# Normalising products with the reciprocal deviation as a broadcast second tensor, in a conv, attention and mixture-of-experts block on one Trainium2 core

## The chip, the cores and the metric

The kernel runs on one core of one Trainium2 chip. The metric is the device time of one execution in microseconds (us). Three executions of the kernel before took 849.36, 851.09 and 851.72 us, with a median of 851.09 us. Five engines work side by side: TensorE (PE, with its weight loads listed apart as PEld), VectorE (DVE), ScalarE (ACT), GpSimd (POOL) and SyncE (SP), which issues the DMAs here. Each engine runs its own instructions in order, and semaphores tie the engines together.

## The reference, cut to what matters

The input is 8 images of 256 channels by 16 x 16 positions. A convolutional block with two window attentions comes first; its output is then taken as 256 tokens of 256 channels for each image. Three layer norms follow in this later half: one ahead of the block's MLP, one ahead of a causal attention with 16 heads, and one ahead of a mixture of 8 experts of which the two best are weighed.

```python
t = out.reshape(B, C, HW * HW).transpose(0, 2, 1)
mu = t.mean(-1, keepdims=True)
var = ((t - mu) ** 2).mean(-1, keepdims=True)
tn = (t - mu) / jnp.sqrt(var + EPS) * n3_w + n3_b
h = jax.nn.gelu(tn @ fc1_w.T + fc1_b, approximate=False)
t = t + (h @ fc2_w.T + fc2_b)
...
t = _to_tokens(x)
t = t + _L1_attn_ref(_ln_t(t), L1_attn_w_qkv, L1_attn_w_out)
t = t + _L1_ffn_ref(_ln_t(t), L1_ffn_gate_w, L1_ffn_expert_w)
```

## The kernel before

The program has three parts, one after the other: `prepare` (weights), `windows` (the convolutional block with its window attentions, up to about 375 us of the profiled execution) and `images` (the rest: the MLP, the causal attention and the experts, image by image). The change lies in `images` alone.

Every engine walks the same list of steps, made by `image_order()`: first the MLP steps of all images with the attention of the first ones filled in, then one slot of some 45 us per image, in which steps of four images stand beside each other. The list is fixed, so an instruction that waits holds back everything behind it on its engine.

The token tiles are [128 partitions, 2, 256] in fp32: 128 tokens on the partitions, 2 tiles of them, 256 channels along the free dimension. A layer norm of one image runs over three engines:

- DVE, `statistics`: two `bn_stats` (L1230) and two `bn_aggr` (L1235) leave mean and variance in `mv`.
- POOL, `deviation`: adds epsilon (L1179) and raises to the power -0.5 (L1182); the result is `rstd`, one number per token.
- DVE, `normalise`: for each of the two token tiles, (x - mean) * rstd into `tn` (L1242). The three norms are MLP (`tn_mlp`, source `t1`), QKV (`tn_qkv`, source `z`) and MOE (`tn_moe`, source `t3`). With 8 images that makes 24 pairs, 48 instructions.
- PE then transposes `tn` to channels (`to_channels`, L910), ACT takes its fp16 high part (L1086 or L1106 to L1109), DVE the low part (L1248, L1262), and the products of `split_products` (L214) follow.

POOL has other work in the same list: `split` (L1209) forms the low part `e2l` of the attention weights, 1536 elements per partition from two SBUF tiles; `widen` (L1195), `mlp_base` (L1189), `stack` (L1199) and `rotated_low` (L1203) do likewise for other tiles. All of them read tiles in SBUF, and so does `normalise`: its source, its mean and its deviation all lie in SBUF. `expert` (L1396) on DVE is a scalar_tensor_tensor with one input in PSUM and one in SBUF; `load` (L1253) on DVE is a tensor_tensor with both inputs in SBUF.

`shifts` takes the row maxima `mx` of the attention, rounds them to bf16 (`mxh`, L1311) and forms the rests (L1313, L1315), once per image. A similar `normalise` in `windows` (L668) is not touched.

Of the kernel before, what the change touches and what calls it, by code (L numbers as in the profile page):

```python
# [6 lines left out]
B, C, HW = 8, 256, 16  # L7
TOK = HW * HW
P = 128
# [193 lines left out]
def freed(eng, semaphore, value):  # L203

    if not (isinstance(value, int) and value <= 0):
        eng.wait_ge(semaphore, value)
# [569 lines left out]
def images(nc, a, out, k):  # L776
# [4 lines left out]
    f32, f16, ALU, ACT, AX, ds = k["f32"], k["f16"], k["ALU"], k["ACT"], k["AX"], k["ds"]  # L781
# [17 lines left out]
    with ExitStack() as own:  # L799
        def pair(name, shape, dt=f32):  # L800
            return [sb(own, f"{name}{p}", shape, dt) for p in R2]

        def one(name, shape, dt=f32):
            return sb(own, name, shape, dt)
# [4 lines left out]
        tn = {MLP: pair("tn_mlp", [P, TILES, C]), QKV: [one("tn_qkv", [P, TILES, C])] * 2,  # L809
              MOE: [one("tn_moe", [P, TILES, C])] * 2}  # L810
        st = [one(f"st2{m}", [P, 2, 6]) for m in range(3)]
        mv = [one(f"mv2{m}", [P, B, 2, 2]) for m in range(3)]
        rstd = [one(f"rstd2{m}", [P, B, 2]) for m in range(3)]
# [13 lines left out]
        mx, mxh = pair("mx2", [P, TILES, L1H]), one("mx2h", [P, TILES, L1H], bf16)  # L827
# [396 lines left out]
        def _(dve):  # L1224
# [14 lines left out]
            def normalise(c, m, src):  # L1239
                dve.wait_ge(ln["rstd"][m], c + 1)  # L1240
                for t in range(TILES):
                    last = nc.vector.tensor_scalar(tn[m][c % 2][:, t, :], src[:, t, :], mv[m][:, c, t, 0:1],  # L1242
                                                   rstd[m][:, c, t:t + 1], ALU.subtract, ALU.mult)
                last.then_inc(ln["norm"][m], 1)

            def low_part(c, m, src, high_done, done):
# [8 lines left out]
            def mlp_normalise(c):  # L1255
                freed(dve, ln["tr"][MLP], c - 1)
                normalise(c, MLP, t1[c % IN_MLP])
# [14 lines left out]
            def qkv_normalise(c):  # L1272
                freed(dve, ln["tr"][QKV], c)
                normalise(c, QKV, tokens_of(c))
# [32 lines left out]
            def shifts(c):  # L1307

                freed(dve, shift_tr, c)
                dve.wait_ge(max2, (c + 1) * GROUPS * 3)  # L1310
                nc.vector.tensor_copy(mxh[:], mx[c % 2][:]).then_inc(mx_step, 1)  # L1311
                dve.wait_ge(mx_step, c * 3 + 1)
                nc.vector.tensor_tensor(mxs[:, :, 1, :], mx[c % 2][:], mxh[:], ALU.subtract).then_inc(mx_step, 1)  # L1313
                dve.wait_ge(mx_step, c * 3 + 2)
                nc.vector.tensor_tensor(mxs[:, :, 0, :], mx[c % 2][:], mxs[:, :, 1, :], ALU.subtract)\  # L1315
                    .then_inc(mx_step, 1)
# [34 lines left out]
            def norm_channels(c):  # L1351
                normalise(c, MOE, t3)
# [49 lines left out]
            for h in range(HALVES):  # L1402
# [10 lines left out]
                 "mlp_low": mlp_low, "narrow": narrow, "statistics": statistics(QKV, tokens_of, t2_done),  # L1413
                 "qkv_normalise": qkv_normalise, "qkv_low": qkv_low,
                 "rotate": rotate, "values": values, "maxima": maxima, "shifts": shifts, "shift_rows": shift_rows,
                 "weigh": weigh, "out_split": out_split, "out_project": out_project,
                 "moe_statistics": statistics(MOE, lambda c: t3, t3_done), "norm_channels": norm_channels,
# [96 lines left out]
```

## Time and profile before

| what | value |
|---|---|
| three timed executions | 849.36, 851.09, 851.72 us |
| profiled execution: its own time | 854.95 us |
| profiled execution: span from first to last instruction | 853.1 us |
| PE busy | 664.2 us (78%) |
| DVE busy | 547.8 us (64%), 1150 instructions |
| ACT busy | 303.2 us (36%) |
| POOL busy | 199.7 us (23%), 144 instructions |
| mean granted TensorE clock | 0.870 |

The profiled execution took 854.95 us by the device's clock, 1.85 us more than its span; it lies 3.9 us above the median of the three timed ones. Busy shares are means over three parts with different limits. No engine is busy throughout, so the time is set by a chain of instructions that passes from engine to engine.

### The profile page before, as it was taken

What the parts mean: (1) busy time and instruction counts of PE and PEld (TensorE: products, weight loads), DVE (VectorE), ACT (ScalarE), POOL (GpSimd) and SP (SyncE); (2) the same over time, 40 slices, a digit from 0 to 9 for tenths busy, and PEclk for the clock granted to TensorE, in tenths of its full rate; (3) what the DMA queues carried; (4) which work ended last, traced back from release to release, by engine and by line L of the source; (5) the groups of instructions that cost most, each with busy time, mean ns of one, the idle gap of its engine ahead of it and who ended that gap; (6) DMA issues with size and microseconds to landing.
All of it is one profiled execution on the core that took longest, in us unless ns stands there. A gap on an engine that the chain in (4) does not pass through costs nothing.

```text
span 853.1 us, 20069 instructions
## 1 busy us (share of the span) xinstructions
PE 664.2 (78%) x8800; PEld 555.7 (65%) x8800; DVE 547.8 (64%) x1150; ACT 303.2 (36%) x462; POOL 199.7 (23%) x144
## 2 busy tenths in 40 slices
PE   5446697988989797757777677787878787979786
PEld 4446586877778686645666455666767676868575
DVE  2276778787686877325664555766768685757455
ACT  3243433433433443117643152414142333323330
POOL 0000000000000000013663443433516161524140
PEclk8567899999999998886888795988989898989798
DMA  5120301011010000001312204030312212040000
GB/s 192 50 70 2 110 15 47 8 41 36 13 36 2 2 3 2 1 26 50 75 34 29 49 15 62 2 63 2 58 19 43 34 39 38 26 63 2 13 14 13
DMA packets 28264, 29.77 MB, mean 35 GB/s; under 512 B 1936, under 2 KB 22544, under 8 KB 28048
## 3 DMA queue, kind: packets, MB, share of 16 engines
q1 hardware_dynamic: 28176, 28.49, 14.4%
q8 instruction: 69, 1.13, 0.6%
q14 instruction: 19, 0.16, 0.1%
HBM read 22.19 MB, written 6.29 MB: 33 GB/s over the span
## 4 chain that ended last, share of the span: by engine, by line
PE 33%; DVE 14%; ACT 2%; issue 2%; POOL 2%; DMA 1%; SPq 0%; DVEq 0%; POOLq 0%; ACTq 0%
PE ps L214 19%; DVE tn_moe L1242 3%; DVE mx L1303 3%; PE ps L910 3%; PE ps L999 2%; PE ps L1025 2%; PE ps L1028 2%; DVE tn_qkv L1242 2%; DVE acc L1396 1%; PE ps L1031 1%; PE ps L1047 1%; DVE tn_mlp L1242 1%; PE ps L1002 1%; DMA ks<-rope_scratch 1%; DVE st L1230 1%
## 5 line engine op out<-in xcount | busy, mean ns | idle before, releaser
L1209 POOL TENSOR_TENSOR e2l<-prob,e2h 128x1536 f16<-128x1536 f32 x32 | 98.9, 3100 | 79.9 <-ACT e2h L1151 79.9
L214 PE MATMUL ps<-secondh,ch_moe 128*128 128x256 f16 (+1 forms) x320 | 85.4, 276 | 3.4 <-DVE cl_moe L1248 3.4
L214 PE MATMUL ps<-secondh,cl_moe 128*128 128x256 f16 (+1 forms) x320 | 85.7, 275 | 0.0
L214 PE MATMUL ps<-secondl,ch_moe 128*128 128x256 f16 (+1 forms) x320 | 85.6, 274 | 0.0
L1303 DVE TENSOR_REDUCE mx<-ps 128x2 f32<-128x512 f32 (+1 forms) x96 | 65.7, 685 | 28.3 <-PE ps L1002 27.9
L214 PE MATMUL ps<-yh,wconvh 128*128 128x256 f16 x288 | 80.9, 281 | 3.3 <-DVE yl L755 3.3
L214 PE MATMUL ps<-yh,wconvl 128*128 128x256 f16 x288 | 80.8, 281 | 0.0
L214 PE MATMUL ps<-yl,wconvh 128*128 128x256 f16 x288 | 80.5, 279 | 0.0
L1396 DVE SCALAR_TENSOR_TENSOR acc<-ps,gate,acc 128x256 f32<-128x256 f32 x112 | 49.0, 479 | 31.8 <-PE ps L214 31.0
L1145 ACT ACTIVATE prob<-ps 128x1536 f32<-128x1536 f32 x32 | 46.4, 1450 | 54.7 <-PE ps L1031 39.5
L999 PE MATMUL ps<-ks,qs 80*128 80x128 f16 (+1 forms) x256 | 40.9, 265 | 30.6 <-DVE mx L1303 29.6
L635 POOL TENSOR_TENSOR rstd<-mv,eps 128x4 f32<-128x4 f32 x8 | 1.6, 199 | 266.0 <-DVE mv L660 266.0
L1151 ACT ACTIVATE e2h<-prob 128x1536 f16<-128x1536 f32 x32 | 46.6, 1479 | 14.2 <-PE ps L1047 14.0
L1086 ACT ACTIVATE ch_moe<-ps 128x512 f16<-128x512 f32 x16 | 9.6, 597 | 117.8 <-PE ps L910 117.8
L999 PEld LDWEIGHTS ps<-ks,qs 80*128 80x128 f16 x256 | 20.0, 102 | 42.0 <-DVE mx L1303 37.6
L1025 PE MATMUL ps<-qs,ks 80*128 80x256 f16 (+1 forms) x256 | 43.3, 278 | 2.2 <-ACT prob L1145 1.6
L1028 PE MATMUL ps<-shift,headb 128*128 128x256 bf16 (+1 forms) x256 | 43.0, 276 | 0.0
L587 ACT ACTIVATE prob<-prob 128x1024 f32<-128x1024 f32 x16 | 16.9, 1058 | 61.6 <-DVE prob L708 60.9
L214 PEld LDWEIGHTS ps<-secondh,ch_moe 128*128 128x128 f16 x320 | 32.6, 104 | 9.4 <-issue 3.2
L494 PE MATMUL ps<-cst,prob 128*128 128x128 f32 x128 | 21.5, 330 | 21.4 <-ACT prob L587 21.4
L214 PEld LDWEIGHTS ps<-secondh,cl_moe 128*128 128x128 f16 x320 | 32.3, 103 | 7.8 <-issue 1.7
L1179 POOL TENSOR_TENSOR rstd<-mv,eps 128x2 f32<-128x2 f32 x24 | 4.8, 198 | 137.2 <-DVE mv L1235 137.2
(214 smaller groups left out, 2146.4 us busy)
## 6 DMA issues: line engine op xcount, KB each, us to landing
weights_stage<-in_second SPq DMA_DIRECT2D x6, 684.0 KB, 4.6
qs<-rope_scratch SPq DMA_DIRECT2D x48, 64.0 KB
ks<-rope_scratch SPq DMA_DIRECT2D x48, 64.0 KB
weights_stage<-in_wconv SPq DMA_DIRECT2D x6, 384.0 KB, 3.5
xw<-in_xw SPq DMA_DIRECT2D x8, 256.0 KB, 2.7
xc<-in_xc SPq DMA_DIRECT2D x8, 256.0 KB, 2.6
rope_scratch<-rh SPq DMA_DIRECT2D x8, 256.0 KB, 2.3
rope_scratch<-rl SPq DMA_DIRECT2D x8, 256.0 KB, 2.3
```

The costliest lines, as they stand in the source:

```text
L214: last = nc.tensor.matmul(out_ap, lhs[x], rhs[w], start=done == 0, stop=done == n - 1)
L494: last = nc.tensor.transpose(psum[p][:, c0:c0 + P], prob[:, c0:c0 + P], ident)
L910: last = nc.tensor.transpose(out_bank[:, h * TOK + t * P:h * TOK + (t + 1) * P], src[:, t, h * P:(h + 1) * P], ident)
L999: nc.tensor.matmul(to[:, m * keys:(m + 1) * keys], qs[p][:, gr * GH + h, q0:q0 + P], ks[p][:, gr * GH + h, 0:keys], start=m == 0, stop=False)
L1025: nc.tensor.matmul(to[:, n * width:(n + 1) * width], ks[p][:, gr * GH + h, k0:k0 + P], qs[p][:, gr * GH + h, q0:TOK], start=n == 0, stop=F ...
L1028: nc.tensor.matmul(to[:, n * width:(n + 1) * width], headb[:, gr * GH + h, :], shift[p][:, q0:TOK], start=False, stop=False)
L1145: nc.scalar.activation(prob[n % 2][:], bank(0, 0, 3), ACT.Exp, scale=SOFTMAX_SCALE).then_inc(exp2, 1)
L1151: nc.scalar.activation(eh[n % 2][:], prob[n % 2][:], ACT.Copy).then_inc(e2_hi, 1)
L1209: nc.gpsimd.tensor_tensor(el[n % 2][:], prob[n % 2][:], eh[n % 2][:], ALU.subtract).then_inc(e2_lo, 1)
L1242: last = nc.vector.tensor_scalar(tn[m][c % 2][:, t, :], src[:, t, :], mv[m][:, c, t, 0:1], rstd[m][:, c, t:t + 1], ALU.subtract, ALU.mult)
L1303: nc.vector.tensor_reduce(mx[c % 2][:, q0 // P, h0:h0 + len(heads)], bank(1, 1).rearrange("p (h m) -> p h m", m=keys), op=ALU.max, axis=AX ...
L1396: nc.vector.scalar_tensor_tensor(acc[c % 2][:, t, :], back_bank(e)[:, t * C:(t + 1) * C], gate[:, t, e:e + 1], (t3 if e == 0 else acc[c % ...
```

## The change

In `normalise` the two-scalar instruction tensor_scalar becomes a scalar_tensor_tensor: the mean stays a per-partition scalar, and the reciprocal deviation, one number per partition, becomes a second tensor input of [128, 256], with a step of zero along the free dimension. The value computed is the same. In `shifts` the rounding copy becomes a tensor_tensor, the maximum of `mx` with itself. The instructions keep their places on every engine; the DVE has as many as before, and PE, ACT, POOL and SP are untouched. Lines behind L1242 move down by one.

```diff
             def normalise(c, m, src):
                 dve.wait_ge(ln["rstd"][m], c + 1)
                 for t in range(TILES):
-                    last = nc.vector.tensor_scalar(tn[m][c % 2][:, t, :], src[:, t, :], mv[m][:, c, t, 0:1],
-                                                   rstd[m][:, c, t:t + 1], ALU.subtract, ALU.mult)
+                    last = nc.vector.scalar_tensor_tensor(tn[m][c % 2][:, t, :], src[:, t, :], mv[m][:, c, t, 0:1],
+                                                          rstd[m][:, c, t:t + 1].to_broadcast([P, C]),
+                                                          ALU.subtract, ALU.mult)
                 last.then_inc(ln["norm"][m], 1)
...
                 dve.wait_ge(max2, (c + 1) * GROUPS * 3)
-                nc.vector.tensor_copy(mxh[:], mx[c % 2][:]).then_inc(mx_step, 1)
+                nc.vector.tensor_tensor(mxh[:], mx[c % 2][:], mx[c % 2][:], ALU.max).then_inc(mx_step, 1)
```

## Rows read from the trace of the kernel before

**Rows 1.** The page's chain that ended last: its shares by line.

```profile
PE ps L214 19%; DVE tn_moe L1242 3%; DVE mx L1303 3%; PE ps L910 3%; PE ps L999 2%; PE ps L1025 2%; PE ps L1028 2%; DVE tn_qkv L1242 2%; DVE acc L1396 1%; PE ps L1031 1%; PE ps L1047 1%; DVE tn_mlp L1242 1%; PE ps L1002 1%; DMA ks<-rope_scratch 1%; DVE st L1230 1%
```

**Rows 2.** Groups by form, DVE: the changed products; busy us, mean ns of one.

```profile
L1242 DVE TENSOR_SCALAR tn_moe<-t,mv,rstd 128x256 f32<-128x256 f32 x16 | 24.2, 1555 | 2.2 <-POOL rstd L1182 2.2
L1242 DVE TENSOR_SCALAR tn_qkv<-z,mv,rstd 128x256 f32<-128x256 f32 x16 | 18.1, 1168 | 0.1
L1242 DVE TENSOR_SCALAR tn_mlp<-t,mv,rstd 128x256 f32<-128x256 f32 x16 | 13.7, 898 | 1.1 <-POOL rstd L1182 1.1
```

**Rows 3.** Timeline at 582 us, POOL, DVE, PE: start us, us, instruction, idle before.

```profile
582.12 0.71 POOL L1182 TENSOR_TENSOR rstd<-rstd,half 128x2 f32<-128x2 f32 x1
582.79 3.09 POOL L1209 TENSOR_TENSOR e2l<-prob,e2h 128x1536 f16<-128x1536 f32 x1
582.86 3.50 DVE L1242 TENSOR_SCALAR tn_moe<-t,mv,rstd 128x256 f32<-128x256 f32 x2
586.41 1.11 PE L910 MATMUL ps<-cst,tn_moe 128*128 128x128 f32 x4 [4.72 <-DVE tn_moe L1242]
```

**Rows 4.** Timeline at 719 us: the first product of such a pair, and POOL.

```profile
718.90 3.09 POOL L1209 TENSOR_TENSOR e2l<-prob,e2h 128x1536 f16<-128x1536 f32 x1
718.96 3.17 DVE L1242 TENSOR_SCALAR tn_moe<-t,mv,rstd 128x256 f32<-128x256 f32 x1
```

**Rows 5.** Timeline at 425 us: a pair that meets two POOL instructions.

```profile
424.49 2.13 POOL L1195 TENSOR_TENSOR hl<-wide,hh 128x1024 f16<-128x1024 f32 x1 [4.73 <-ACT hh L1119]
425.72 2.32 DVE L1242 TENSOR_SCALAR tn_mlp<-t,mv,rstd 128x256 f32<-128x256 f32 x2
426.58 1.31 POOL L1189 TENSOR_TENSOR t<-t,fc2b 128x512 f32<-128x512 f32 x1
```

**Rows 6.** L1253, two inputs in SBUF: ns min/median/max, then the timeline at 400 us.

```profile
L1253 DVE TENSOR_TENSOR xc<-xc,relu x8: 678/688/1672, 381.4 to 428.0; 128x512 f32<-128x512 f32 x8
...
399.56 2.13 POOL L1195 TENSOR_TENSOR hl<-wide,hh 128x1024 f16<-128x1024 f32 x1 [5.73 <-ACT hh L1119]
400.57 1.67 DVE L1253 TENSOR_TENSOR xc<-xc,relu 128x512 f32<-128x512 f32 x1 [5.08 <-ACT relu L1092]
401.64 1.72 POOL L1189 TENSOR_TENSOR t<-t,fc2b 128x512 f32<-128x512 f32 x1
407.03 1.67 DVE L1253 TENSOR_TENSOR xc<-xc,relu 128x512 f32<-128x512 f32 x1 [1.05 <-ACT relu L1092]
```

**Rows 7.** Timeline at 547 us: a DVE pair with one SBUF input, under POOL.

```profile
547.54 6.17 POOL L1209 TENSOR_TENSOR e2l<-prob,e2h 128x1536 f16<-128x1536 f32 x2 [8.10 <-ACT e2h L1151]
552.09 0.88 DVE L1396 SCALAR_TENSOR_TENSOR acc<-ps,gate,acc 128x256 f32<-128x256 f32 x2 [0.62 <-PE ps L214]
```

**Rows 8.** Groups by form, DVE: durations of related instructions; busy us, mean ns of one.

```profile
L668 DVE TENSOR_SCALAR xn<-xw,mv,rstd 128x256 f32<-128x256 f32 x16 | 5.9, 410 | 9.9 <-POOL rstd L637 9.9
L668 DVE TENSOR_SCALAR xn<-ps,mv,rstd 128x256 f32<-128x256 f32 x16 | 7.9, 537 | 0.0
L1396 DVE SCALAR_TENSOR_TENSOR acc<-ps,gate,acc 128x256 f32<-128x256 f32 x112 | 49.0, 479 | 31.8 <-PE ps L214 31.0
L747 DVE SCALAR_TENSOR_TENSOR y<-ps,ybias 128x256 f32<-128x256 f32 x16 | 6.0, 417 | 4.6 <-PE ps L214 4.6
L762 DVE SCALAR_TENSOR_TENSOR wconvl<-weights_stage,wconvh 128x768 f16<-128x768 f32 x6 | 5.6, 954 | 6.9 <-ACT wconvh L616 6.9
L762 DVE SCALAR_TENSOR_TENSOR secondl<-weights_stage,secondh 128x1368 f16<-128x1368 f32 x6 | 9.5, 1583 | 2.1 <-ACT secondh L616 2.1
L1311 DVE CAST mx2h<-mx 128x32 bf16<-128x32 f32 x8 | 1.4, 172 | 0.0
L1313 DVE TENSOR_TENSOR mx2s<-mx,mx2h 128x32 f32<-128x32 f32 x8 | 1.5, 192 | 0.3
```

**Rows 9.** The chain in order of time: first and last piece of L1242, of 21 pairs.

```profile
386.49 0.42 DVE tn_mlp L1242
...
833.51 0.75 DVE tn_moe L1242 x2
```

## The prediction

> **What bounds the kernel now.** I began with the chain of waits on the page [rows 1], since no engine is busy throughout. PE's products (L214) hold the largest share, but L1242, the line that is changed, stands in it three times, with 3%, 2% and 1% of the span. That is a lot for a subtract and a multiply on 256 elements. The groups by form say why [rows 2]: the 48 instructions took 24.2 + 18.1 + 13.7 = 56.0 us, with means of 1555, 1168 and 898 ns, while the same form in the windows part takes 410 ns [rows 8]. At 410 ns the 48 would take 19.7 us. Some 36 us are therefore waiting inside the instructions, and the view of waits cannot show that, because the instruction has already begun.
>
> The timeline shows what it waits for. At 582 us POOL finishes the deviation (582.12 + 0.71) and goes straight on to e2l, which runs from 582.79 to 585.88. The DVE pair starts at 582.86 and takes 3.50 us, to 586.36; PE has been idle for 4.72 us when it gets the tile at 586.41 [rows 3]. At 719 us the first of such a pair can be seen alone [rows 4]: it ends at 722.13, which is 0.14 us after POOL's end at 721.99. So the instruction starts, stands still until POOL is done, and then needs 0.14 us for its 256 elements. The second of the pair adds 0.33 us (3.50 - 3.17). Where POOL has two instructions waiting, they alternate with the pair [rows 5]: the first product waits for POOL's end at 426.62, POOL's next runs to 427.89, and the second product ends at 428.04.
>
> An instruction with one input in SBUF does not do this: L1396 takes 0.88 us a pair at 552.09, in the middle of 6.17 us of e2l [rows 7]. The question of the change is on which side the new form falls.
>
> **The new form under POOL.** It is a scalar_tensor_tensor with two tensor inputs in SBUF, x and the broadcast deviation. No row shows such a broadcast input beside a busy POOL. The nearest row is L1253, two dense SBUF inputs [rows 6]: 688 ns in the median, but 1.67 us at 400.57, where POOL held on until 401.69. It ended at 402.24, 0.55 us after POOL. A second of the eight, at 407.03 us, took 1.67 us as well. So two SBUF inputs wait for POOL just as the old form does; what differs is the stretch after it, 0.55 us for 512 elements against 0.14 us for 256. POOL's next, L1189, took 1.72 us there in place of 1.31 [rows 5, 6], so it in turn waited for the longer DVE instruction. I take the new form to wait too. The bounds are no wait left at all, worked out as the first rival, and the full wait.
>
> The Trainium skill, page "SBUF — State Buffer", section "Who interferes with whom", speaks against the change here. It says that a DVE instruction with two SBUF inputs contends with a GpSimd instruction that reads SBUF, because the second input comes through a read interface which the two engines share. It says the same of tensor_scalar in its two-port mode, and that an instruction with at most one SBUF input outside that mode does not contend. The L1253 and L1396 rows agree; neither shows a zero-step input.
>
> **The new form's own time.** The slope of L762, two SBUF inputs, is (1583 - 954)/(1368 - 768) = 1.05 ns per element, so 256 elements need 0.27 us after a wait in place of 0.14: 0.13 us more. Without a wait, the nearest rows for the whole instruction are L1396 at 479 ns (same operation, width and one scalar read per partition, first input in PSUM) and L747 at 417 ns (no such scalar) [rows 8]. I take 479, since the new form keeps the mean as such a scalar. Against 410 that is 0.07 us more; against 417 only 0.01. The increase is smaller than 0.13 because the old form reads two such scalars and the new one only one: with PSUM as first input two scalars cost 537 ns, one 479 and none 417, some 60 ns each [rows 8].
>
> A page would make this step larger. "VectorE: DVE Perf Modes" of the Trainium skill, section on the TRN2 errata, gives 58 cycles plus one per element, halved elements for fp32 tensor_scalar, at 0.96 GHz; as an estimate that is 194 ns before and 327 ns after, 0.13 us per instruction, and the sum below would be +5.7 in place of +4.3. The 410 and 479 ns rows differ from both figures, and the page's table has no term for the scalars; the sum goes by the rows.
>
> **Per pair.** Three kinds:
> - no POOL in the way: a pair takes 0.75 us [rows 9] and will take 0.88, as the L1396 pair does [rows 7]: +0.13.
> - a wait behind one POOL instruction: +0.13 after the wait, and the second adds 0.40 (0.88 - 0.48) in place of 0.33: +0.20.
> - a POOL instruction between the two: +0.13 for the first, which pushes POOL's instruction back, and +0.13 for the second: +0.27.
>
> **The sum.** I followed the chain through the images part and marked each pair in it [rows 9]: 21 of 24, the first at 386 us, the last at 833.51. Four meet no POOL (386, 391, 411, 834 us). Eleven wait behind one e2l (seven MOE pairs from 536 to 801 us, four QKV pairs from 563 to 699). Six have a POOL instruction between the two products (413, 426, 437, 449, 481, 516). The three left (395, 405, 442 us) are off the chain, hidden by PE's products. 4 x 0.13 + 11 x 0.20 + 6 x 0.27 = 0.5 + 2.2 + 1.6 = 4.3 us. With 417 ns it would be 4 x 0.02 + 11 x 0.14 + 6 x 0.27 = 3.2; with all 24 pairs on the path at +0.27, 6.5.
>
> The cast of shifts (172 ns) becomes a tensor_tensor of the L1313 shape, 192 ns [rows 8]: 0.02 us, eight times 0.16 at most, and only the first of the eight lies in the chain. I count 0.02. No instruction changes its place, so no queue is passed and no wait is added. What is late next is PE's transposes (L910), and all that follows in their slot, since PE already waits for exactly this [rows 3]. The work of the windows part is untouched.
>
> Against the profiled execution's own 854.95 us this makes 859.3. That execution lies 3.9 us above the median of the three timed ones; on the median, 851.09 + 4.3 = 855.4 us, or +0.5%. About 0.3%, 2.6 us, is what a measurement of this kernel can tell from no change.
>
> **The rivals.**
> 1. *The broadcast input does not count as a second stream, and the pairs stop waiting for POOL.* For it: the deviation is a single number per partition, and no row shows a zero-step input under POOL. Against it: L1253, both times it met POOL. Price: 36 us of waiting over 18 pairs, one of them (442 us) off the chain, so 34 at most; less 21 x 0.13 = 2.7 us for the slower instruction: 820 us. Not all of it need pass on, since the QKV pairs stand between PE's products and other DVE work; if only the MOE pairs gain (24.2 - 16 x 0.41 = 17.6 us), less 2.7, the time is 836. I say 825. It decides at the first pair behind e2l: 0.88 us or about 3.7.
> 2. *The wait stays and the lengthening is partly taken up.* The chain is one path; where another ends just behind it, or where less than 479 ns is needed, some of the 4.3 vanishes. For it: QKV pairs do not feed PE at once, so up to 4 x 0.20 + 2 x 0.27 + 0.13 = 1.5 us could be lost, and 417 ns takes off another 1.1. Against it: the MOE pairs are waited for directly [rows 3]. Price: 4.3 - 1.5 - 1.1 = 1.7 us, 852.8 us, no difference that can be measured.
> 3. *DVE gets ahead of POOL.* POOL's e2l starts only 0.07 us before the pair [rows 3], and one scalar less to read is worth 60 ns. If the first product goes ahead, e2l moves back by up to 0.5 us and the second waits for its end, about 0.15 us later than otherwise in each of seven MOE pairs: +1 us, 856.4. It stays inside the forecast.
>
> That the change does not take effect can be left out: the built program has the scalar_tensor_tensor in all 48 places.
>
> **How the numbers follow.** The wait stays and is passed on (with rival 3): 0.67, from 853.6 to 857.5 us on its own. Rival 2: 0.18, 851 to 853.6. Rival 1: 0.15, 820 to 836. So slower 0.67, same 0.18, faster 0.15. The predicted time is that of the first, 855.4. The range goes from 851.0 to 857.7: it takes in rival 2 and leaves out rival 1 and a little at each end, some 2 in 10.
>
> **What the profile after would show.** Right: MOE pairs behind e2l of 3.6 to 3.7 us; the 48 products about 60 us busy; the first of a pair ending 0.27 us after POOL's end, not 0.14; products without POOL at 470 to 490 ns; L1189 between two products at about 1.45 us; the same 21 pairs in the chain. Wrong: MOE pairs of 0.88 us under a running e2l (rival 1), or pairs longer as said while PE's wait before L910 is not (rival 2). What would upset the forecast most is a zero-step second input that is read otherwise than a dense one.

## The result and the profile after

The changed kernel takes 855.77 us in the median of 19 runs, the kernel before 849.51 us in 19 runs beside it. The ratio is 1.0079 with an interval of 1.0055 to 1.0102: slower by 4.7 to 8.7 us, 6.7 us in the middle. The forecast was 4.3 us and slower.

The page's chain of waits has the same links as before [rows 1]; L1242 keeps its 3%, 2% and, for the MLP, 1%:

```profile
PE ps L214 19%; DVE tn_moe L1242 3%; PE ps L910 3%; DVE mx L1304 3%; PE ps L999 2%; PE ps L1025 2%; PE ps L1028 2%; DVE tn_qkv L1242 2%; DVE acc L1397 1%; DVE tn_mlp L1242 1%; PE ps L1031 1%; PE ps L1047 1%; PE ps L1002 1%; DMA ks<-rope_scratch 1%; DVE st L1230 1%
```

The groups by form of the changed kernel, which answer to [rows 2] (busy us, mean ns of one):

```profile
L1242 DVE SCALAR_TENSOR_TENSOR tn_moe<-t,mv,rstd 128x256 f32<-128x256 f32 x16 | 25.6, 1642 | 2.2 <-POOL rstd L1182 2.2
L1242 DVE SCALAR_TENSOR_TENSOR tn_qkv<-z,mv,rstd 128x256 f32<-128x256 f32 x16 | 19.7, 1271 | 0.1
L1242 DVE SCALAR_TENSOR_TENSOR tn_mlp<-t,mv,rstd 128x256 f32<-128x256 f32 x16 | 15.1, 985 | 1.1 <-POOL rstd L1182 1.1
```

Together 60.4 us, against 56.0 before: +4.4 us. The means are still two to three and a half times the 0.48 us that the product takes alone. The waiting has not gone.

The timeline of the changed kernel at 584 us shows it, beside [rows 3, 4]: POOL, the DVE pair, its first product alone, and PE (start, duration, idle before):

```profile
583.47 0.71 POOL L1182 TENSOR_TENSOR rstd<-rstd,half 128x2 f32<-128x2 f32 x1
584.15 3.09 POOL L1209 TENSOR_TENSOR e2l<-prob,e2h 128x1536 f16<-128x1536 f32 x1
...
584.22 3.70 DVE L1242 SCALAR_TENSOR_TENSOR tn_moe<-t,mv,rstd 128x256 f32<-128x256 f32 x2
...
584.22 3.31 DVE L1242 SCALAR_TENSOR_TENSOR tn_moe<-t,mv,rstd 128x256 f32<-128x256 f32 x1
...
587.97 1.11 PE L910 MATMUL ps<-cst,tn_moe 128*128 128x128 f32 x4 [4.92 <-DVE tn_moe L1242]
```

POOL's e2l ends at 587.24; the first product ends at 587.53, 0.29 us later, where the old form needed 0.14. The pair takes 3.70 us in place of 3.50, and PE's idle time grows from 4.72 to 4.92 us, the same 0.20.

A pair with a POOL instruction between its products, as in [rows 5], and a pair that meets no POOL, timeline of the changed kernel:

```profile
425.58 2.13 POOL L1195 TENSOR_TENSOR hl<-wide,hh 128x1024 f16<-128x1024 f32 x1 [5.19 <-ACT hh L1119]
427.67 1.45 POOL L1189 TENSOR_TENSOR t<-t,fc2b 128x512 f32<-128x512 f32 x1
...
426.82 2.58 DVE L1242 SCALAR_TENSOR_TENSOR tn_mlp<-t,mv,rstd 128x256 f32<-128x256 f32 x2
...
386.87 0.88 DVE L1242 SCALAR_TENSOR_TENSOR tn_mlp<-t,mv,rstd 128x256 f32<-128x256 f32 x2 [1.08 <-POOL rstd L1182]
```

The pair is 2.58 us long in place of 2.32, and L1189 between the two products 1.45 in place of 1.31: DVE's longer product now holds POOL up by another 0.14 us. The free pair is 0.88 us.

The chain in order of time still passes through L1242 from its first pair to its last, in the same 21 pairs, as in [rows 9]:

```profile
387.28 0.49 DVE tn_mlp L1242
...
833.96 0.89 DVE tn_moe L1242 x2
```

The span of this one execution is 854.2 us, only 1.1 us above that of the execution before. Single runs of the kernel before lay between 840.8 and 855.34 us, those of the changed one between 850.12 and 859.0, so two profiles cannot show where 6.7 us are; that there are some is shown by the runs together.

### The profile page after: what moved, and what is told of

Read it like the earlier page. It is cut to its first block, busy times and chain, and to the rows that moved or that the text cites. A ratio compares the mean times of both kernels' runs of the same rounds, so it can differ in the third digit from the quotient of the medians.

```text
span 854.2 us, 20069 instructions
## 1 busy us (share of the span) xinstructions
PE 657.0 (77%) x8800; PEld 552.1 (65%) x8800; DVE 552.3 (65%) x1150; ACT 303.1 (35%) x462; POOL 200.9 (24%) x144
## 4 chain that ended last, share of the span: by engine, by line
PE 33%; DVE 15%; ACT 2%; issue 2%; POOL 2%; DMA 1%; SPq 0%; DVEq 0%; POOLq 0%; ACTq 0%
PE ps L214 19%; DVE tn_moe L1242 3%; PE ps L910 3%; DVE mx L1304 3%; PE ps L999 2%; PE ps L1025 2%; PE ps L1028 2%; DVE tn_qkv L1242 2%; DVE acc L1397 1%; DVE tn_mlp L1242 1%; PE ps L1031 1%; PE ps L1047 1%; PE ps L1002 1%; DMA ks<-rope_scratch 1%; DVE st L1230 1%
## 5 line engine op out<-in xcount | busy, mean ns | idle before, releaser
L214 PE MATMUL ps<-secondh,ch_moe 128*128 128x256 f16 (+1 forms) x320 | 85.1, 275 | 3.4 <-DVE cl_moe L1249 3.4
L214 PE MATMUL ps<-secondh,cl_moe 128*128 128x256 f16 (+1 forms) x320 | 85.8, 275 | 0.0
L214 PE MATMUL ps<-secondl,ch_moe 128*128 128x256 f16 (+1 forms) x320 | 85.7, 274 | 0.0
L214 PE MATMUL ps<-yh,wconvh 128*128 128x256 f16 x288 | 82.1, 285 | 2.7 <-DVE yl L755 2.7
L214 PE MATMUL ps<-yh,wconvl 128*128 128x256 f16 x288 | 82.0, 285 | 0.0
L214 PE MATMUL ps<-yl,wconvh 128*128 128x256 f16 x288 | 81.5, 283 | 0.0
L999 PEld LDWEIGHTS ps<-ks,qs 80*128 80x128 f16 x256 | 20.0, 103 | 43.3 <-DVE mx L1304 38.8
L494 PE MATMUL ps<-cst,prob 128*128 128x128 f32 x128 | 24.2, 361 | 25.9 <-ACT prob L587 25.9
L1028 PE MATMUL ps<-shift,headb 128*128 128x256 bf16 (+1 forms) x256 | 41.0, 265 | 0.0
L494 PEld LDWEIGHTS ps<-cst,prob 128*128 128x128 f32 x128 | 20.6, 188 | 29.9 <-issue 29.0
L214 PEld LDWEIGHTS ps<-secondh,ch_moe 128*128 128x128 f16 x320 | 32.3, 103 | 9.4 <-issue 3.2
```

Of the source, the lines that this page charges most:

```text
L214: last = nc.tensor.matmul(out_ap, lhs[x], rhs[w], start=done == 0, stop=done == n - 1)
L494: last = nc.tensor.transpose(psum[p][:, c0:c0 + P], prob[:, c0:c0 + P], ident)
L999: nc.tensor.matmul(to[:, m * keys:(m + 1) * keys], qs[p][:, gr * GH + h, q0:q0 + P], ks[p][:, gr * GH + h, 0:keys], start=m == 0, stop=False)
L1028: nc.tensor.matmul(to[:, n * width:(n + 1) * width], headb[:, gr * GH + h, :], shift[p][:, q0:TOK], start=False, stop=False)
```

## The experiments

The table holds what was measured; each ratio is taken against runs of the kernel before that were made beside the experiment. "Products" is the busy time of the normalising products in the profile (56.0 us before; with the extra products where an experiment adds them). The clock is the mean granted TensorE clock over the compared runs; the kernel before has 0.877 (33 runs), the changed kernel 0.873 (19 runs).

| kernel | products, us | ratio to before (interval) | clock |
|---|---|---|---|
| the changed kernel | 60.4 | 1.0079 (1.0055 to 1.0102) | 0.873 |
| products alone | 59.7 | 1.0070 (1.0039 to 1.0101) | 0.872 |
| maximum alone | 56.1 | 0.9997 (0.996 to 1.0035) | 0.878 |
| MOE deviation in PSUM | 38.8 | 0.9709 (0.9669 to 0.975) | 0.891 |
| POOL held, old product | 37.7 | 0.9614 (0.9578 to 0.965) | 0.895 |
| POOL held, new product | 41.8 | 0.9718 (0.9686 to 0.9751) | 0.887 |
| three more products a pair | 83.1 | 1.0329 (1.0295 to 1.0362) | 0.864 |
| POOL held, QKV moved | 25.9 | 0.9515 (0.9477 to 0.9552) | 0.896 |
| QKV moved | 41.1 | 0.9824 (0.9792 to 0.9856) | 0.884 |

**The two halves of the change.** The first experiment keeps the rounding copy and changes only the products; the second changes only the copy, as in the diff of the change.

> Only the 48 normalising products are scalar_tensor_tensor; the rounding copy of shifts stays a copy. My theory: every pair still waits for POOL and is 0.13 to 0.27 us longer, 4.4 us of DVE busy time in all, 21 of 24 pairs on the chain: +4.3 us on the time, ratio about 1.005. If the part of the measured ratio 1.0079 that the sum does not reach (2.4 us) comes from the maximum in shifts, this run stays at 1.005; if it comes with the products, it shows 1.007 to 1.008 here as well.

> Only the rounding copy of shifts becomes a maximum of a tile with itself; the products stay as before. My theory: 8 x 0.01 to 0.02 us, no difference that can be measured, ratio 0.998 to 1.002. The rival, that the missing 2.4 us come from here, expects about 1.003.

The products alone make 1.0070, the maximum alone 0.9997. So what the change costs comes with the products: their interval, 3.3 to 8.6 us, leaves out zero. That the 2.4 us which the sum did not reach come with them too is likely, but not shown, since the interval of the maximum alone, 3.4 us less to 3.0 us more, takes them in. The maximum took 183 ns against 172 for the cast, eight times 0.01 us.

**One stream from SBUF.** The MOE products get their broadcast deviation from PSUM. An instruction and a wait are added ahead of them.

```diff
...
                 for t in range(TILES):
+                    if m == MOE:
+                        dev = bank(0, 3)[:, 256:258]
+                        if t == 0:
+                            nc.vector.tensor_copy(dev, rstd[m][:, c, :]).then_inc(dev_copied, 1)
+                            dve.wait_ge(dev_copied, c + 1)
+                        last = nc.vector.scalar_tensor_tensor(tn[m][c % 2][:, t, :], src[:, t, :],
+                                                              mv[m][:, c, t, 0:1],
+                                                              dev[:, t:t + 1].to_broadcast([P, C]),
+                                                              ALU.subtract, ALU.mult)
+                        continue
...
```

> The kernel before, but the MOE products are a scalar_tensor_tensor whose broadcast second input lies in PSUM: DVE copies the two deviations to two free PSUM columns first (one more instruction and wait, some 0.25 us a pair), so the product has one tensor input in SBUF and reads the same broadcast shape. My theory (what waits for POOL is a second stream from SBUF, or the old form's own use of it): MOE pairs fall from 3.50 us to 0.88 plus 0.25 under a running e2l, 6 x 2.4 + 1.4 = 16 us less, one pair 0.4 longer; ratio 0.98 to 0.985. The rival, that any instruction with a source in SBUF and a broadcast input, or any scalar_tensor_tensor on tiles in SBUF, waits for POOL: pairs of about 3.9 us, ratio 1.003.

The timeline of this kernel at 618 us, POOL, DVE and PE:

```profile
617.90 3.10 POOL L1209 TENSOR_TENSOR e2l<-prob,e2h 128x1536 f16<-128x1536 f32 x1
...
617.96 0.16 DVE L1245 COPY ps<-rstd 128x2 f32<-128x2 f32 x1
618.15 0.87 DVE L1247 SCALAR_TENSOR_TENSOR tn_moe<-t,mv,ps 128x256 f32<-128x256 f32 x2
...
619.08 0.95 PE L910 MATMUL ps<-cst,tn_moe 128*128 128x128 f32 x4 [1.96 <-DVE tn_moe L1247]
```

The same operation, the same shape, the same zero step, begun 0.25 us after e2l: 0.87 us for the pair, and POOL takes its 3.10 us. So it is not the operation and not the broadcast that waits. In this form the pair waits for POOL with both inputs in SBUF, and with one of them in PSUM it does not. The copy runs under e2l unhindered as well. The time falls by 25 us where I had expected 16.

**POOL held back.** The old product stays; POOL lets the MOE pair go first. The second kernel does the same with the new product.

```diff
...
                     nc.gpsimd.tensor_tensor(rstd[m][:, c, :], rstd[m][:, c, :], half[:, 0:2], ALU.pow)\
                         .then_inc(ln["rstd"][m], 1)
+                    if m == MOE:
+                        pool.wait_ge(ln["norm"][m], c + 1)
...
```

> The kernel before (tensor_scalar), but POOL waits after the deviation of an MOE norm until the MOE pair is done, and only then goes on to e2l. My theory: the pair finds POOL idle and takes 0.75 us in place of 3.50; e2l starts 0.8 to 0.9 us later, and PE's weigh step has some 7 us to spare behind it. 6 x 2.75 + 1.8 = 18 us less at most, ratio 0.978 to 0.985. The rival, that the time of the slot is set by e2l and all behind it and the wait of the pair was covered: ratio 1.00.

> The changed kernel, with POOL held until the MOE pair is done. The MOE pairs no longer meet e2l, so the change costs them only 0.14 us a pair (0.88 in place of 0.74); MLP and QKV pairs still meet POOL and are 0.14 to 0.27 us longer. My theory: 8 x 0.14 + 0.2 x 4 + 0.27 x 6 + 3 x 0.14 = 4.0 us more than the same hold with the old product (815.5 us), about 819.5, ratio to before 0.966. If the extra cost of the change comes from slow matmuls behind a long gap on PE, less is lost here than in the changed kernel, 3 to 4 us; if every us of product costs 1.55 us wherever it stands, 6 us: 821.5.

The timeline of the hold with the old product, at 615 us:

```profile
615.34 0.73 DVE L1244 TENSOR_SCALAR tn_moe<-t,mv,rstd 128x256 f32<-128x256 f32 x2
...
616.15 3.10 POOL L1211 TENSOR_TENSOR e2l<-prob,e2h 128x1536 f16<-128x1536 f32 x1 [0.85 <-DVE tn_moe L1244]
...
616.13 0.66 PE L910 MATMUL ps<-cst,tn_moe 128*128 128x128 f32 x4 [1.62 <-DVE tn_moe L1244]
```

The pair takes 0.73 us and POOL loses 0.85. The expectation was at most 18 us less; it is 33 (0.9614 of 850.7). The products became 18.3 us shorter, so this cannot be the products alone. With the new product under the same hold the ratio is 0.9718, which is 0.0104 or 8.8 us above the hold with the old one (each ratio is uncertain by some 3 us), where products of 41.8 and 37.7 us differ by 4.1. This lies above both of the figures expected, and nearer to the 6 us of every us costing the same wherever it stands than to the 3 to 4 us of slow matmuls behind a long gap. With the gaps at the MOE pairs short in both kernels, long gaps there cannot be what makes this difference.

The view by stretches shows where the rest of the 33 us comes from. Each row is the 5 us behind a MOE pair; the columns are the length, the busy time of PE, PEld, DVE, ACT and POOL with instruction counts, the granted clock, the DMA share and GB/s. The kernel before:

```profile
586.36:591.36 5.00, 4.95 (x26) 3.76 (x27) 1.29 (x2) 0.60 (x1) 0.00 (x0) 0.50 0.00 0
...
631.88:636.88 5.00, 4.94 (x36) 3.89 (x37) 1.30 (x3) 0.60 (x1) 0.00 (x0) 0.56 0.02 3
```

The changed kernel:

```profile
587.92:592.92 5.00, 4.95 (x26) 3.81 (x27) 1.29 (x2) 0.60 (x1) 0.00 (x0) 0.50 0.00 0
635.29:640.29 5.00, 4.94 (x26) 3.82 (x27) 1.29 (x3) 0.60 (x1) 0.00 (x0) 0.50 0.01 3
```

POOL held, old product:

```profile
616.07:621.07 5.00, 4.94 (x80) 4.50 (x81) 2.96 (x11) 2.38 (x4) 3.10 (x1) 1.00 0.01 3
656.60:661.60 5.00, 4.94 (x80) 4.50 (x81) 2.95 (x11) 2.38 (x4) 3.10 (x1) 1.00 0.00 0
```

POOL held, new product:

```profile
615.67:620.67 5.00, 4.94 (x42) 3.93 (x43) 1.44 (x4) 1.04 (x2) 3.09 (x1) 0.66 0.01 3
656.54:661.54 5.00, 4.94 (x42) 3.91 (x43) 1.44 (x4) 1.03 (x2) 3.09 (x1) 0.66 0.00 0
```

After an idle gap of 4.72 us [rows 3] the clock stands at 0.50, its lower level of 1.2 GHz, and PE gets through 26 matmuls in 5 us. After the 1.62 us of the hold it stays at 1.00 and PE gets through 80. The counts overstate the loss, because the later ones among the 80 are short. The work that is the same, 26 matmuls from the first L910 to the first L214 behind it, takes 4.96 us before (from 586.41) and 2.59 us under the hold (from 616.13), as the starts of that L214 in the two kernels show:

```profile
591.37 0.21 PE L214 MATMUL ps<-secondh,ch_moe 128*128 128x8 f16 x1
...
618.72 0.17 PE L214 MATMUL ps<-secondh,ch_moe 128*128 128x8 f16 x1
```

How much this is in all can be read from the whole stretch from the first MOE pair to the last, which holds the same 2865 matmuls in each kernel. The rows are the kernel before, POOL held with the old product, and POOL held with the new one:

```profile
536.42:833.51 297.09, 242.73 (x2865) 203.88 (x2865) 198.24 (x458) 95.50 (x89) 114.98 (x52) 0.89 0.17 30
...
531.44:794.09 262.65, 227.07 (x2865) 193.79 (x2865) 179.87 (x459) 95.12 (x88) 115.28 (x52) 0.96 0.19 34
...
534.41:798.11 263.70, 226.72 (x2865) 194.04 (x2865) 181.81 (x458) 95.06 (x88) 115.31 (x52) 0.96 0.17 33
```

With the old product the stretch loses 34.4 us. PE's idle time (length less busy time) falls by 18.8 us, from 54.4 to 35.6, about what the products became shorter by; and the same matmuls take 15.7 us less, at a clock of 0.96 in place of 0.89. (The PSUM kernel gains beyond its products in the same way: 232.0 us busy at 0.94 in this stretch.) So a pair that waits for POOL is paid for twice: once as the gap, and once more as slow matmuls behind it.

With the new product under the same hold PE's gap is 1.76 us at 615 us, and there the clock is 0.66. But the length of this gap alone does not decide. Of the seven MOE pairs in the stretch, the old product under the hold has one, behind a gap of 1.94 us, with a clock below 1.00 over those matmuls; the new product has four, behind 1.76 to 2.08 us, and three at 1.00, one of them behind 2.09 us. In the kernel with both edits (below) the same matmuls took 4.24 us behind a gap of 1.43 us at 574 us. What tips it is not told by these rows. Nor do they explain the 8.8 us: over the whole stretch the two holds differ by 1.1 us and PE's busy time is the same. Their profiles differ more ahead of the first MOE pair, where nothing is held, by 3.5 us; the rest of the 8.8 us was not found.

**A dose.** Three more old products in each normalise, into a tile that nothing reads.

```diff
...
+                for n in range(3):
+                    last = nc.vector.tensor_scalar(dose[:, (c * 3 + m) % 4 * 3 + n, :], src[:, 1, :], mv[m][:, c, 1, 0:1],
+                                                   rstd[m][:, c, 1:2], ALU.subtract, ALU.mult)
                 last.then_inc(ln["norm"][m], 1)
...
```

> The kernel before, with three more tensor_scalar products in each normalise, into a tile that nothing reads (extra work, outputs as before). Each adds 0.33 us, 1.0 us a pair, 21 of 24 pairs on the chain. If a us on a pair costs a us: +21 us, ratio 1.025. If it costs more, since PE idles longer and its clock stays at the lower level for longer: 1.55 times as much, +32 us, ratio 1.038. If some pairs have slack: +12 to +18, ratio 1.014 to 1.021.

The groups by form of this kernel:

```profile
L1246 DVE TENSOR_SCALAR dose<-t,mv,rstd 128x256 f32<-128x256 f32 x48 | 19.5, 460 | 0.0
...
L1246 DVE TENSOR_SCALAR dose<-z,mv,rstd 128x256 f32<-128x256 f32 x24 | 8.4, 402 | 0.0
```

28 us more (1.0329 of 848.96), between the 21 and the 32 expected: 25 to 31 by the interval. A us on a pair costs 1.2 to 1.5 us if the 21 us that I had on the chain are taken as the dose. By the busy time of all products, 27.1 us more, it would be 1.0; part of that busy time overlaps (a product alone takes 0.40 us, the next begins 0.33 us after it) and some is off the chain. So the pairs as a whole had no slack to speak of, and the cost of a us lies at one or somewhat above.

**The QKV product moved,** with the hold and without it.

```diff
...
-    -1, 7), ("weigh", 0, 1), ("maxima", -1, 8), ("expert", 1, 5), ("qkv_normalise", -3), ("maxima", -1, 9),
-    ("weigh", 0, 2), ("maxima", -1, 10), ("store", 2), ("expert", 1, 6), ("split", 0, 3), ("expert", 1, 7),
+    -1, 7), ("weigh", 0, 1), ("maxima", -1, 8), ("expert", 1, 5), ("maxima", -1, 9),
+    ("weigh", 0, 2), ("maxima", -1, 10), ("store", 2), ("expert", 1, 6), ("qkv_normalise", -3), ("split", 0, 3), ("expert", 1, 7),
...
```

> The kernel before (tensor_scalar) with POOL held until the MOE pair is done, and the QKV product moved in the list from behind the sixth expert to behind the seventh, where DVE waits for PE and POOL has nothing to do. My theory: the four late QKV pairs fall from 2.25 to 0.75 us as well, 6 us off the hold alone (815.5), 809 us, ratio 0.952; the rival, that those pairs stood beside a wait for PE anyway, expects 815 again.

> The kernel before with only the QKV product moved behind the seventh expert. My theory: four pairs of 2.25 us become 0.75, 6 us less, ratio 0.993, while MOE pairs stay at 3.50. The rival, that the DVE work behind the pair waits for PE anyway: ratio 1.00.

With both edits the kernel takes 809.38 us, 0.9515 of before, as expected: the fastest version, and it uses the old product. The move alone gives 0.9824, 15 us where I had expected 6. I had counted four pairs only. The groups by form of the kernel with the move alone show the rest:

```profile
L1242 DVE TENSOR_SCALAR tn_moe<-t,mv,rstd 128x256 f32<-128x256 f32 x16 | 21.1, 1361 | 2.2 <-POOL rstd L1182 2.2
...
L1242 DVE TENSOR_SCALAR tn_qkv<-z,mv,rstd 128x256 f32<-128x256 f32 x16 | 10.6, 705 | 0.0
L1242 DVE TENSOR_SCALAR tn_mlp<-t,mv,rstd 128x256 f32<-128x256 f32 x16 | 9.4, 632 | 1.1 <-POOL rstd L1182 1.1
```

All three norms wait less than in [rows 2], 41.1 us in place of 56.0: a move of one DVE instruction shifted which pairs meet POOL throughout the part. Here the products became 14.9 us shorter, as much as the time.

## Why the prediction was right

**The wait stays.** This was the step on which the sign hung, drawn from the two L1253 rows [rows 6]. The changed kernel's pairs stop for POOL as before (584.22, 3.70 us), and the PSUM experiment shows that it is the second input's place in SBUF, not the operation or the zero step, that makes them stop. The first rival, a pair of 0.88 us under e2l, is what one gets with the deviation in PSUM, and only there. The Trainium skill states on the page "SBUF — State Buffer", section "Who interferes with whom", that a DVE instruction with two SBUF inputs contends with a GpSimd instruction that reads SBUF; this trace agrees for a zero-step second input too (3.70 us against 0.87 us in PSUM).

**The size per pair.** +0.13, +0.20 and +0.27 us were predicted; 0.13 (0.88 against 0.75), 0.20 (3.70 against 3.50) and 0.26 (2.58 against 2.32) were measured in the pairs shown. The new form's own time is 470 to 490 ns as said. The busy time of all 24 pairs rose by 4.4 us; the 4.3 of the sum was for the 21 on the chain, and by the two timelines these became 3.9 us longer. The difference lies in the six pairs with a POOL instruction between their products, which grew by 0.10 to 0.26 us where 0.27 was predicted for each, and in the MOE pair at 762 us, which grew by 0.02. The Trainium skill's page "VectorE: DVE Perf Modes", section on the TRN2 errata, with its 58 cycles plus one per element, would as an estimate have made 0.27 of each free pair; the rows show 0.13.

**DVE ahead of POOL,** the third rival, did not come about: e2l starts 0.07 us ahead of the pair at 584 us, as before the change, and the pair waits for it.

**The maximum in shifts** cost nothing that could be measured, as said.

**The sum on the time.** Here the step was too small: it passed each us of a pair on as one us of time. Measured are 6.7 us, 4.7 to 8.7, for 4.3. The second rival, 1.7 us with the rest taken up, lies below the interval, and the dose found no slack in the pairs as a whole. What was left out is PE's clock. The rows below are the stretches from the first MLP pair to the first MOE pair and from there to the last, in four kernels: before, maximum alone, products alone and changed.

```profile
386.16:536.42 150.26, 111.97 (x935) 88.39 (x935) 86.76 (x179) 67.84 (x104) 68.85 (x59) 0.80 0.23 43
536.42:833.51 297.09, 242.73 (x2865) 203.88 (x2865) 198.24 (x458) 95.50 (x89) 114.98 (x52) 0.89 0.17 30
...
384.05:531.69 147.64, 108.60 (x935) 86.42 (x935) 86.78 (x179) 67.58 (x104) 68.86 (x59) 0.83 0.23 44
531.69:828.78 297.09, 242.77 (x2865) 203.94 (x2865) 198.29 (x458) 95.50 (x89) 114.98 (x52) 0.89 0.17 30
...
382.49:534.26 151.77, 111.82 (x935) 87.70 (x935) 89.12 (x178) 68.29 (x104) 71.10 (x59) 0.80 0.22 42
534.26:829.03 294.77, 238.90 (x2865) 201.54 (x2865) 199.59 (x458) 95.07 (x88) 114.49 (x52) 0.90 0.17 30
...
386.87:538.73 151.86, 111.50 (x935) 87.98 (x935) 89.05 (x179) 67.83 (x104) 70.06 (x59) 0.80 0.23 43
538.73:833.96 295.23, 238.85 (x2865) 201.28 (x2865) 200.37 (x458) 95.41 (x89) 114.96 (x52) 0.90 0.17 30
```

PE's idle time over both stretches is 92.7 and 93.4 us with the old products, 95.8 and 96.7 with the new ones: 2.5 to 4.1 us more, about what the pairs on the chain became longer by. So far the sum was right. PE's busy time for the same matmuls moves by as much or more. In the first stretch it is 108.6 us in one kernel with the old products, at a clock of 0.83, and 112.0 in the other, at 0.80, where the new ones have 111.5 and 111.8. (The holds and the PSUM kernel differ from the others only behind this stretch. With the old products they have 108.5 and 108.9 us there, at 0.83; with the new one 111.3, at 0.80.) So the changed kernel loses some 3 us there to the clock against three of the four profiles with old products. In the second stretch PE's busy time is 3.9 us lower with the new products, where the clock is 0.90 in place of 0.89, so that this stretch is some 2 us shorter although its pairs are longer. The clock thus took and gave 3 to 4 us, and no term of the prediction stood for that. That the sum came as near as it did is in part luck.

Over the runs the clock took more than it gave: its mean fell from 0.877 to 0.873, which is a share at the lower level of 2 x 0.123 = 24.6% against 25.4%, or 209 us of 848.6 against 217 of 855.4 (means of the runs). Of these 8.6 us more, 4.3 would be the longer gaps themselves if a gap counts at the lower level, and work at half speed in the other 4.3 loses 2.2 us. That adds to 6.5 us. A straight line of time against mean clock through the single runs agrees: at the same clock the changed kernel lies 3.9 us (2.2 to 5.5) above the other, and the rest goes with the clock. This is a correlation, since a longer gap can lower the mean clock by itself. That the remaining 2.4 us come in this way is argued, not shown: in the profiles the clock gives back in the second stretch what it takes in the first, so they show no such loss in sum. (Whole spans do not compare at this size: in the profiles the first MLP pair starts between 382.5 and 386.9 us, behind a part that no edit touches.) The interval's lower end, 4.7 us, is also close enough to 4.3 that the two could nearly agree without it.

## What to carry to other kernels

When a short DVE instruction has a mean several times its own time, look in the timeline for a POOL instruction that ends just before it does: here exchanging a scalar for a second tensor in SBUF did not help, since both forms waited for POOL, while the second tensor in PSUM or a POOL instruction held back by less than one us took the wait away. Price such a wait on PE's side as well, for a gap there may be followed by matmuls at half the clock; in the hold 18 us of shorter products gave 33 us. A change of a few us may be outweighed by what the clock does, so compare idle and busy time of PE apart, over stretches with the same matmuls. And a change of the order on one engine shifts meetings with another throughout, so count them again over the whole part.

## What the runs showed of the hardware that I had not expected

Under the hold, with PE's gaps before the MOE transposes between 1.43 and 1.94 us, the granted clock stayed at 1.00 over the matmuls behind them for six pairs of seven; with the new product and gaps of 1.57 to 2.09 us it did so for three of seven, and for the other four it was 0.66 over the 5 us behind the pair. So a gap of less than 2 us was followed by the lower level in some places and not in others. A DVE scalar_tensor_tensor with its broadcast input in PSUM and its other input in SBUF ran in 0.87 us a pair beside a POOL tensor_tensor that took its usual 3.10 us.
